# VectorE: three kinds of stage of a slot's second half stand behind the next slot's maximum

## The edit

VectorE's walk through the plan takes the stages kprod (lower part of the keys), qprod, groups0 and weights0 of a slot's second half out of their place before the next slot's maximum and puts them behind it, ahead of the stages of that slot's first half. In the plan all kprod but the first, all groups0 and all weights0 stand in second halves; all qprod stand in first halves, which the change leaves. The other engines are as before.

```diff
-SPLITS = {}
+BEHIND_MAXIMA = ("kprod", "qprod", "groups0", "weights0")
...
         for g in range(SLOTS_IN_ALL):
             for stage, n in PLAN[2 * g - 1]:
-                if stage in stages:
+                if stage in stages and stage not in BEHIND_MAXIMA:
                     stages[stage](n)
...
             if 0 <= v < UNITS:
                 maxima(v, q)
                 if q == PAIRS - 1:
                     shifts(v)
-            for stage, n in PLAN[2 * g]:
+            for stage, n in [(stage, n) for stage, n in PLAN[2 * g - 1] if stage in BEHIND_MAXIMA] + PLAN[2 * g]:
                 if stage in stages:
                     stages[stage](n)
```

## The computation

```python
q = (layernorm(x) @ q_w + q_b); k, v = ctx @ kv_w + kv_b          # 16 heads of 16
attn = softmax(einsum('bhnd,bhmd->bhnm', q * 0.25, k))             # layer 1 also clips the scores
x = x + tanh(g) * (attn @ v @ proj_w + proj_b)
scores = sigmoid(layernorm(x) @ gate_w.T)                          # layer 0
grp = scores_c.reshape(N, 4, 2).sum(-1); best 2 groups, then top 4 of 8; weights * 2.5 / their sum
x = x + tanh(g) * (sum_e cw[e] * mlp_e(layernorm(x)) + shared mlp)
# layer 1: top 2 of 8 experts, softmax weights, relu mlp with hidden size 1024
```

## Where the time went without the edit

| | before |
|---|---|
| median of 3 runs | 999.35 us (997.95 to 999.37) |
| span of the profiled execution | 991.2 us |
| TensorE busy | 902.5 us, 91% |
| VectorE busy | 735.9 us, 74% |
| ScalarE busy | 471.3 us, 48% |
| chain that ended last | TensorE 66%, VectorE 19% |
| the maximum (L1354) | 128 times, 1216 ns each |

### Its profile

How to read it: one execution, slowest core, us unless ns; L and a number is a source line. 1 busy time by engine, 2 the same in 40 slices (tenths; PEclk the granted TensorE clock), 3 DMA queues, 4 the chain that set the end, 5 groups by cost and what they waited for, 6 DMA issues and landing times.

```text
span 991.2 us, 18403 instructions
## 1 busy us (share of the span) xinstructions
PE 902.5 (91%) x6561; PEld 741.6 (75%) x6561; DVE 735.9 (74%) x1511; ACT 471.3 (48%) x835; POOL 243.0 (25%) x379
## 2 busy tenths in 40 slices
PE   6788999999999998999988887888889999999995
PEld 5566777777767776777756555657779999999995
DVE  3455667777676768888896898978858888887784
ACT  2135644444534443344433444443256666666773
POOL 5010211020201000020101113323235555553332
PEclk9799999999999999999999867779799999999998
DMA  6876886055061435374554884342377766667772
GB/s 163 161 149 128 187 198 138 24 94 105 22 107 47 70 81 103 81 149 100 126 111 122 171 205 101 95 130 56 124 241 229 219 214 214 213 210 218 234 259 41
DMA packets 128524, 139.69 MB, mean 141 GB/s; under 512 B 12337, under 2 KB 121161, under 8 KB 128305
## 3 DMA queue, kind: packets, MB, share of 16 engines
q1 hardware_dynamic: 119296, 127.59, 51.7%
q0 software_dynamic: 7488, 10.39, 4.9%
q10 hardware_dynamic: 1648, 0.53, 0.2%
HBM read 108.50 MB, written 29.44 MB: 139 GB/s over the span
## 4 chain that ended last, share of the span: by engine, by line
PE 66%; DVE 19%; issue 5%; ACT 3%; DMA 3%; POOL 2%; SPq 1%; POOLq 0%; DVEq 0%; ACTq 0%
PE bank L1014 11%; PE bank L839 9%; PE by_query L998 7%; PE by_key L998 7%; PE bank L849 5%; DVE rowmax L1354 4%; PE value_bank L781 4%; PE by_query L742 3%; PE bank L685 3%; DVE probs L1379 3%; PE bank L808 3%; PE bank L728 2%; PE bank L694 2%; PE by_key L763 2%; DVE stats L1309 2%
## 5 line engine op out<-in xcount | busy, mean ns | idle before, releaser
L1152 ACT ACTIVATE probs<-by_key 128x1024 f32<-128x1024 f32 x128 | 130.7, 1021 | 96.8 <-PE by_key L763 96.1
L1354 DVE TENSOR_REDUCE rowmax<-by_query 128x4 f32<-128x1024 f32 x128 | 155.6, 1216 | 18.2 <-PE by_query L742 18.1
L1889 POOL TENSOR_SCALAR rstd<-moments 128x2 f32<-128x2 f32 x32 | 10.5, 328 | 504.8 <-DVE moments L1313 504.7
L1949 POOL DMA_INDIRECT out_x<-x,token_i x39 | 67.0, 1718 | 130.3 <-ACT x L1260 100.7
L742 PE MATMUL by_query<-stack_k,stack_q 48*128 48x256 f32 x512 | 68.2, 347 | 26.0 <-DVE rowmax L1354 25.5
L742 PEld LDWEIGHTS by_query<-stack_k,stack_q 48*128 48x128 f32 x512 | 41.0, 197 | 64.6 <-DVE rowmax L1354 37.3
L1014 PE MATMUL bank<-w_hi,h_hi 128*128 128x256 f32 x312 | 88.3, 283 | 0.0
L1014 PE MATMUL bank<-w_lo,h_hi 128*128 128x256 f32 x312 | 88.3, 283 | 0.0
L1014 PE MATMUL bank<-w_hi,h_lo 128*128 128x256 f32 x312 | 88.3, 283 | 0.0
L781 PE MATMUL value_bank<-probs,values 128*32 128x256 f32 x1024 | 77.3, 424 | 8.9 <-DVE probs L1379 8.7
L849 PE MATMUL bank<-w_down,hidden 128*128 128x256 f32 x288 | 80.5, 403 | 3.7 <-DVE summed L1417 1.8
(11 more groups left out here) (263 smaller groups left out, 2237.4 us busy)
## 6 DMA issues: line engine op xcount, KB each, us to landing
w<-in_L_ffn_W SPq DMA_DIRECT2D x46, 1024.0 KB
lower<-lower SPq DMA_DIRECT2D x64, 256.0 KB, 5.4
stack_k<-qk SPq DMA_DIRECT2D x96, 128.0 KB, 5.1
stack_q<-qk SPq DMA_DIRECT2D x96, 128.0 KB, 7.0
qk<-hi SPq DMA_DIRECT2D x31, 256.0 KB, 2.4
qk<-lo SPq DMA_DIRECT2D x31, 256.0 KB, 2.7
rows<-w_gate SPq DMA_DIRECT2D x8, 264.0 KB, 4.6
x<-in_x SPq DMA_DIRECT2D x8, 256.0 KB, 7.5
```

The lines of the kernel that those rows point to most:

```text
L1152: ac.activation(probs[i % 4][:, :, :, :].rearrange("p k h s -> p h k s"), by_key[:, :, :].rearrange("p h (k s) -> p h k s", k=2), ACT.Exp) ...
L1354: dv.tensor_reduce(rowmax[u % 2][:, :, p, :], by_query[:, :, :].rearrange("p h (t s) -> p h t s", t=TT), AX, ALU.max).then_inc(sem.max_don ...
L1949: po.indirect_dma_start(out[:, :], bass.IndirectOffsetOnAxis(ap=token_i[:, n:n + 1].bitcast(U32), axis=0), ysb[i % 3][:, t, :], None, comp ...
```

## Forecast, written ahead of the run

It took TensorE as the limit until 400 us and VectorE increasingly from 400 to 600 us. A 6 us gain, less perhaps 1 us for DMA and 2 us for the bank, left 3 us: 996.5 us, range 991.5 to 1002.0 us.

## Measured

New time over old: 1.0088, so slower.

The changed kernel took 1003.47 us (median of 20 runs, 997.55 to 1010.97), the kernel before 996.52 us in the same series (20 runs, 991.46 to 1005.90). The ratio is 1.0088, 95% interval 1.0067 to 1.0109: slower, by some 7 to 9 us.

A forecast was written before the change was run, and what follows sets the result against it.

The forecast's parts named there:

- Where the kernel is bound: Attention part: TensorE limits until 400 us, busy 94 to 98 of every 100; from 400 to 600 us VectorE works 85 and 81.
- The idle time before the keys' lower part comes back: VectorE, 440 to 600 us: 3.4 us of idle time comes back, and about one more from 400 to 440 us.
- The waits for the maximum shrink by 2 us: TensorE, 440 to 640 us: of 14.5 us in ten waits for the maximum, another 2 us is gained.
- VectorE's waits for DMA: VectorE-bound part: DMA waits, 5.5 us in the stage, take up perhaps 1 us of the gain.
- The step that failed: TensorE-bound part: keys' bank released some 1.2 us later, its third use waits; 0.2 us at about ten, 2 us lost.
- The strongest way to the other side: Later bank release stops TensorE about 0.7 us at all 15 key products, 10 us against 4 gained: 1005 us; slower had 0.23.
- Group choice and weights only change places: VectorE-bound part: the work of groups and weights only changes places; what comes back is idle time.

## Review

### Why the prediction was wrong

The kernel became 0.88% slower (ratio 1.0088, 1.0067 to 1.0109), 1003.47 us; the prediction had 996.5 us, with 991.5 to 1002.0 us, and faster as the likeliest outcome. It counted from 999.35 us, the median of three runs; in the series of the result the kernel before took 996.52 us. So it forecast 3 us less, and the loss was 7 to 9 us.

Main cause, shown: the keys' product sits in one of three banks of PSUM that all side stages share in turn, and VectorE's lower part is its last reader. Behind the maximum that read comes later, and the third user of the banks after it, the turned values (TensorE's transposition of the weighted values) or an expert's gate product, stops TensorE: 13.0 us in eight waits of 0.4 to 2.8 us, none before. Moving the keys alone gave 1.0082 (1.0033 to 1.0131) and the same 13.0 us. Leaving VectorE's order as it was and only holding the bank until the next maximum gave 1.0126 (1.0074 to 1.0179). Freeing the bank by a copy that ScalarE makes, with the new order kept, took all those waits away and gave 1.0032 (0.9989 to 1.0075), and the copy is not what helped: in VectorE's old order it gave 1.0056 (1.0012 to 1.0100).

- **Where the kernel is bound.** The prediction said TensorE until 400 us, VectorE more and more from 400 to 600 us. That held for the busy times, and the loss lay between the first and last of layer 0's gate products, 427.9 to 440.1 us. But the prediction counted the bank's cost only for the part until 400 us. Three of the eight waits, 5.0 us, came at 430, 476 and 523 us, and the longest of them was paid like those before: across the wait of 2.83 us that ended at 475.65 us the changed kernel's gate products fell behind those of the kernel before by another 4.2 us, across the one of 2.84 us at 249.79 us by 4.1 us. Between the waits some of it comes back, as from 8.6 to 5.4 us between 257 and 369 us.
- **The idle time before the keys' lower part comes back, 3.4 us from 440 to 600 us.** It vanished there, and over the whole kernel it fell from 33.3 to 7.5 us. But that time was not gained: VectorE's busy time is the same (735.9 and 737.0 us), and its idle time turned up before other work. These are its longest waits, before and then after:

```profile
DVE act_t L1494 <- ACT act_gate L1185: 40.1, 38, 3.6
DVE lo L1335 <- ACT hi L1054: 33.3, 15, 5.5
DVE lo L1345 <- ACT hi L1064: 30.5, 15, 9.8
DVE rowmax L1354 <- PE by_query L742: 18.1, 20, 2.7
...
DVE x L1512 <- PE bank L849: 15.7, 13, 2.3
```
```profile
DVE act_t L1494 <- ACT act_gate L1185: 52.1, 43, 3.6
DVE lo L1345 <- ACT hi L1064: 31.3, 14, 9.8
DVE rowmax L1354 <- PE by_query L742: 24.6, 23, 2.7
DVE x L1512 <- PE bank L849: 22.2, 17, 2.3
...
DVE lo L1335 <- ACT hi L1054: 7.5, 2, 4.5
```

  25.8 us less before the keys; 12.0 + 6.5 + 6.5 = 25.0 us more before the experts' gate parts (act_t), the maxima and the adding up of experts. VectorE keeps its order and is fed by others; it mostly changed what it waited for. The prediction also let the maximum run in that idle time. That holds only where the scores are there by then. At the key product of unit 8 (that of the wait at 249.79 us) the 2.58 us of idle time in the kernel before ended 0.95 us before the scores began, and the maximum started 1.52 us after them in both kernels; the same is so at the waits that ended at 207, 430 and 476 us. These four waits are 9.2 of the 13.0 us: the bank came later and the maximum no earlier.
- **The waits for the maximum shrink by 2 us.** They shrank more, 25.5 to 19.0 us, but only 14.5 to 13.4 us from 440 to 640 us, the stretch that the prediction looked at, and the waits for the clipped probabilities grew from 8.7 to 12.0 us. VectorE's waits for DMA, counted as 1 us given back, fell from 5.5 to 3.7 us between 440 and 600 us and rose from 5.5 to 6.9 us over the whole kernel, about as counted.
- **The step that failed: the keys' bank is released one maximum later and costs 0.2 us each about ten times, 2 us.** The mechanism was right and so was the rough number of stops, the term was mis-sized: 13.0 us, 1.6 us each. Two things were missed. First, the size of one wait was assumed, not read from a timeline: at the eight places the kernel before has only 0.3 to 1.4 us between the end of the keys' lower part and TensorE's arrival at the third user. At the key product of unit 8 it is 0.73 us, and TensorE arrives 0.66 us after the next scores began (247.03 to 247.69 us). Second, the release moves by more than the 1.2 us of a maximum. The maximum first needs its scores: with it directly ahead of the keys' lower part and nothing else moved, that part ended 2.6 us after the scores began instead of as they began, and 7.0 us of these waits remained. In the change the experts' parts of the same half slot, which stood behind the keys' lower part, stand ahead of it too, and they wait for ScalarE themselves; then it is 3.5 us after the scores began, and this overtaking is the other 6.0 us.
- **The strongest way to the other side.** It was this one: 0.7 us at all 15 key products against 4 us of gain, 1005 us. The path is right. That its time is only 1.5 us from the measured one is in part luck: counted from its own base of 999.35 us it is a loss of 6 us, against the 7 to 9 measured, and the number of stops was eight instead of 15, each longer, 1.6 us on average.
- **Group choice and weights only change places.** Moved alone they gave 1.0020 (0.9980 to 1.0059): no effect on the time that these runs show. Yet most of the shorter waits for the maximum come from them: alone they bring these from 25.5 to 19.2 us, the keys alone to 21.8.

What stays open: whether the earlier maximum is worth anything once the bank is free. With the copy, the new order had 1.0032 and the old one 1.0056 (1.0012 to 1.0100) of the kernel before; the difference of 0.2% has the size of the 3 us that the prediction counted, but the intervals overlap.

The Trainium skill, Perfetto Trace Analysis, section Optimizing Tensor Performance, says that independent matmul groups should rotate through different PSUM banks, so that evacuating one overlaps the next group's matmuls. The trace agrees and adds a limit: three banks do rotate here, and a release that comes 3.6 us later, counted from the start of the next scores, is more than the 0.73 us that the rotation leaves at that place, so TensorE waits 2.84 us.

### What to carry to other kernels

Before moving a reader of a shared buffer down its engine's order, find the stage that takes the buffer next and read from the timeline when it gets there: the time between today's release and that moment is all the slack there is. Count everything that will stand in front of the moved read, with the waits of those operations, not only the one operation it was moved behind. Idle time in front of an operation on an engine fed by others is worth nothing by itself; it counts only where filling it lets the limiting engine start sooner.

### What the runs showed of the hardware

With a wait of TensorE of 2.8 us more can be lost than the wait. After two of them the changed kernel's matmuls ran at half clock. Windows around the one at 475.65 us (after the five engines: granted clock, DMA share, GB/s):

```profile
470.00:472.80 2.80, 2.80 (x18) 2.07 (x17) 0.95 (x3) 1.05 (x5) 0.00 (x0) 1.00 1.00 195
475.60:477.70 2.10, 2.05 (x7) 1.87 (x8) 1.92 (x4) 0.00 (x0) 0.00 (x0) 0.50 1.13 174
477.70:480.00 2.30, 2.30 (x10) 1.86 (x9) 1.67 (x6) 0.00 (x0) 1.15 (x3) 0.79 1.16 166
```

The granted clock was 1.00 before the wait and 0.50 (1.2 GHz) after it, and four down products took 1.91 us instead of 1.03. In the kernel with the keys alone moved, the same wait at the same time (2.84 us, ended at 475.65 us) was followed by a granted clock of 1.00:

```profile
475.60:477.70 2.10, 2.05 (x12) 1.87 (x13) 2.06 (x5) 0.00 (x0) 0.00 (x0) 1.00 1.13 173
```

Across this wait the gate products fell behind those of the kernel before by 2.9 us with the keys alone moved, and by 4.2 us with the whole change. That the waits bring the clock down is not shown. Between its first and last gate product the changed kernel's clock fell to half seven times, four of them (161.2, 250.0, 379.7 and 475.2 us) within half a microsecond of the end of one of the eight waits. But the kernel before fell to half four times in that stretch, at 395.9 and 433.5 us with no wait above 1.3 us since 281.8 us. The Trainium skill, TensorE: Matmul & The Clock Gate, section What's actually happening, gives 1.2 GHz as the clock of an idle or cold TensorE; the 0.50 agrees with that level.

Between the last maximum and layer 1's first expert product, the profiles fall into two groups without regard to the edit: 83.4 to 84.1 us at a mean granted clock of 0.88 (before, keys alone, old order with the copy) and 87.7 to 88.7 us at 0.81 (the change and the four others). A span of one profile against another is uncertain by these 4 us; the ratios above come from the timed runs, not from one profile.
